# Expert blocks' attention: running maxima and shift rows made per half of the queries

### What does this kernel compute?

```python
def _L0_ffn_ref(x, ...):              # x: (4, 1024, 128), after a layernorm
    def _gqa(x, qw, qb, kw, kb, vw, vb, ow, ob):   # 16 query heads, 4 key heads, width 8
        ...
        scores = jnp.einsum('bhqd,bhkd->bhqk', q, k) / np.sqrt(HEAD_DIM).astype(np.float32)
        attn = jax.nn.softmax(scores, axis=-1)     # full rows of 1024 keys
        out = jnp.einsum('bhqk,bhkd->bhqd', attn, v)
        ...
        return out @ ow + ob
    src = x + _gqa(x, ...)
    src = _rmsnorm(src, norm1_w)
    src = src + _moe(src, gate_w, w1, w2)          # 8 experts, top 2
    return _rmsnorm(src, norm2_w)
```

### What was edited?

Row maxima and shift rows are made per half of the queries (512 of them) instead of per unit: a half has 32 reductions, one transpose and one pair of shift rows, written in eight DMAs instead of four for a whole unit, each half waiting for the one before to land. The opening section makes only the first half of unit 0; the first batch makes the second half itself, within its first nine slots. Instead of a fixed rate of 5/4 and then 4/4 pairs of maxima a slot, a slot gets maxima by a weight: 12, less a number for the kind of side work beside it, and never less than what the due time of the half asks for. They are spread up to slot 123 of 128. REST, the empty steps behind the heads' pieces, goes from 4 to 5.

```diff
-        mpart = fsb("mpart", [P, REP * NT * 2])
-        m_tok = fsb("m_tok", [P, REP * NT])
-        sh = fsb("sh", [REP * NT, F_KV, 2, P], BF16)
+        mpart = fsb("mpart", [P, 2, REP * NT])
+        m_tok = fsb("m_tok", [P, 2, REP * NT // 2])
+        sh = fsb("sh", [REP * NT // 2, F_KV, 2, 2, P], BF16)
...
-        NM = REP * NT * 2
+        NM = REP * NT
         NP = NM // 2
...
-        REST = 4
+        REST = 5
...
-        def maxima_tensor(pe, u, k, n):
-
-            p, qt, half = n // (2 * NT), n // 2 % NT, n % 2
+        def maxima_tensor(pe, u, qh, k, n):
+
+            p, qt, half = n // NT, 4 * qh + n // 2 % 4, n % 2
             i = k * NM + 2 * n
             if i + 1 >= MAX_BANKS:
                 pe.wait_ge(F["mxd"], i + 2 - MAX_BANKS)
...
                 pe.matmul(PS[:, MAX_AT + (i + r) % MAX_BANKS, :], q_op[rows, 2 * u + p, qt * P:(qt + 1) * P],
                           k_op[rows, u, half * HALF:(half + 1) * HALF], start=True, stop=True).then_inc(F["mx"], 1)
 
...
+                if n == 0 and k >= 2:
+                    dve.wait_ge(F["m"], k - 1)
+                dve.tensor_reduce(mpart[:, qh, col:col + 1], PS[:, MAX_AT + (i + r) % MAX_BANKS, :], AX,
...
+        def shift_sync(sp, u, qh, k):
+            sp.wait_ge(F["lo2"], k + 1)
             if k:
-                dve.wait_ge(F["mt"], k)
-            dve.tensor_reduce(m_tok[:, :], mpart[:, :].rearrange("p (m k) -> p m k", k=2), AX,
-                              ALU.max).then_inc(F["m"], 1)
-
-        def shift_vector(dve, u, k):
-            dve.wait_ge(F["mt"], k + 1)
-            dve.tensor_scalar(sh[:, u, 0, :], PS[0:REP * NT, 7, 0:P], -1.0, None, ALU.mult).then_inc(F["hi2"], 1)
-            dve.wait_ge(F["hi2"], k + 1)
-            dve.scalar_tensor_tensor(sh[:, u, 1, :], PS[0:REP * NT, 7, 0:P], -1.0, sh[:, u, 0, :], ALU.mult,
-                                     ALU.subtract).then_inc(F["lo2"], 1)
-
-        def shift_sync(sp, u, k):
-            sp.wait_ge(F["lo2"], k + 1)
+                sp.wait_ge(F["shl"], 16 * SHIFT_LOADS * k)
             for i in range(2):
                 for r in range(2):
                     row = TILE * r + SHIFT + i
-                    sp.dma_start(q_op[row:row + 1, 2 * u:2 * u + 2, :].rearrange("o p (j n) -> o (p j) n", n=P),
-                                 sh[2 * NT * r:2 * NT * (r + 1), u, i, :]).then_inc(F["shl"], 16)
-
-        SHIFT_LOADS = 4
+                    for p in range(2):
+                        h = (2 * r + p) * 4
+                        sp.dma_start(q_op[row:row + 1, 2 * u + p, qh * HALF:(qh + 1) * HALF]
+                                     .rearrange("o (j n) -> o j n", n=P),
+                                     sh[h:h + 4, u, qh, i, :]).then_inc(F["shl"], 16)
+
+        SHIFT_LOADS = 8
 
         LATER = 3
 
-        def maxima_plan(more):
-
-            units = F_KV if more else F_KV - 1
-            plan, done, ahead = [[] for slot in range(2 * NS)], 0, 2 * (2 * NP * 4 // AHEAD // 2)
-            for slot in range(2 * NS):
-                due = slot * AHEAD // 4 + 1 if slot < ahead // 2 else NP + 1 + (slot - ahead // 2) * PACE // 4
-                while done < min(due, NP * units):
+        def halves(tail, more):
+
+            own = [] if tail else [(0, 1)]
+            return own + [(u, qh) for u in range(1, F_KV) for qh in range(2)] + ([(0, 0), (0, 1)] if more else [])
+
+        YIELD = {"heads": 3, "turn": 2, "mix": 9, "zt": 2, "q": 9, "kv": 9, "v": 7, "source": 2, "moments": 5, "logits": 3,
+                 "gate": 4}
+        FULL = 12
+
+        def maxima_plan(tail, more):
+
+            todo, beside = halves(tail, more), pieces_by_step(tail, more)
+            last = 2 * NS - LATER - 2
+            weight = []
+            for slot in range(last + 1):
+                piece = beside[slot // 2] if slot // 2 < len(beside) else None
+                weight.append(FULL - (YIELD.get(piece[0], 0) if piece else 0))
+            total = NP * len(todo)
+            plan, done, sum_ = [[] for slot in range(2 * NS)], 0, 0
+            for slot in range(last + 1):
+                sum_ += weight[slot]
+                due = -(-total * sum_ // sum(weight))
+                for k, (u, qh) in enumerate(todo):
+                    if k < len(todo) - (2 if more else 0):
+                        wanted = 2 * (STEPS * u + NT * qh) - LATER - SLACK
+                        start = wanted - 2 * NT if k else 0
+                        if slot >= start:
+                            due = max(due, NP * k + min(NP, -(-NP * (slot + 1 - start) // (wanted - start))))
+                while done < min(due, total):
                     plan[slot].append(divmod(done, NP))
                     done += 1
                     if done % NP == 0:
                         plan[slot].append((done // NP - 1, "tokens"))
-                        plan[slot + LATER].append((done // NP - 1, "shift"))
-            assert done == NP * units
+                        plan[(slot + LATER + 1) // 2 * 2].append((done // NP - 1, "shift"))
+            assert done == total
             return plan
 
+        SLACK = 4
...
-                if st == 0 and u:
-                    pe.wait_ge(F["shl"], 16 * SHIFT_LOADS * u)
+                if st % NT == 0 and (u, st // NT) in todo[:2 * (F_KV - 1) + (0 if tail else 1)]:
+                    pe.wait_ge(F["shl"], 16 * SHIFT_LOADS * (todo.index((u, st // NT)) + 1))
...
-            shift_sync(sp, 1, 0)
+            todo = halves(tail, more)
+
+            def shifts(*which):
+                for u, qh in which:
+                    k = todo.index((u, qh)) if u or not more or not tail and qh and len(done) == 0 else len(todo) - 2 + qh
+                    shift_sync(sp, u, qh, k)
+                    done.append(k)
+
+            done = []
+            if not tail:
+                shifts((0, 1))
+            shifts((1, 0), (1, 1))
             if not more:
-                shift_sync(sp, 2, 1)
-                shift_sync(sp, 3, 2)
+                shifts((2, 0), (2, 1), (3, 0), (3, 1))
+                assert done == list(range(len(todo)))
                 return
             if not tail:
                 parts_sync(sp)
                 operands(0)
-            shift_sync(sp, 2, 1)
+            shifts((2, 0), (2, 1))
             if tail:
                 parts_sync(sp)
                 operands(0)
             else:
                 operands(1)
-            shift_sync(sp, 3, 2)
+            shifts((3, 0), (3, 1))
             if tail:
                 operands(1)
             operands(2)
-            shift_sync(sp, 0, 3)
+            shifts((0, 0), (0, 1))
             operands(3)
             operands_loaded(sp)
-            sp.wait_ge(F["shl"], 16 * SHIFT_LOADS * F_KV)
+            sp.wait_ge(F["shl"], 16 * SHIFT_LOADS * len(todo))
+            assert done == list(range(len(todo)))
 
...
-                shift_sync(sp, 0, 0)
+                shift_sync(sp, 0, 0, 0)
...
-                    maxima_vector(dve, 0, n)
-                tokens_vector(dve, 0)
-                shift_vector(dve, 0, 0)
+                    maxima_vector(dve, 0, 0, n)
+                tokens_vector(dve, 0, 0)
+                shift_vector(dve, 0, 0, 0)
```

More of the change, by code:

```diff
@@ L1177, in maxima_tensor, with shift_tensor @@
                           k_op[rows, u, half * HALF:(half + 1) * HALF], start=True, stop=True).then_inc(F["mx"], 1)
-        def shift_tensor(pe, k):
+        def shift_tensor(pe, qh, k):
             pe.wait_ge(F["m"], k + 1)
-            pe.transpose(PS[0:REP * NT, 7, 0:P], m_tok[:, :], ident[:, :]).then_inc(F["mt"], 1)
-        def maxima_vector(dve, k, n):
-            p, qt, half = n // (2 * NT), n // 2 % NT, n % 2
+            pe.transpose(PS[0:NM // 2, 7, 0:P], m_tok[:, qh, :], ident[:, :]).then_inc(F["mt"], 1)
@@ L1185, in maxima_vector @@
+        def maxima_vector(dve, qh, k, n):
+            p, half = n // NT, n % 2
             i = k * NM + 2 * n
             for r in range(2):
-                col = ((2 * r + p) * NT + qt) * 2 + half
+                col = ((2 * r + p) * 4 + n // 2 % 4) * 2 + half
                 dve.wait_ge(F["mx"], i + r + 1)
-                if n == 0 and k:
-                    dve.wait_ge(F["m"], k)
-                dve.tensor_reduce(mpart[:, col:col + 1], PS[:, MAX_AT + (i + r) % MAX_BANKS, :], AX,
+                if n == 0 and k >= 2:
+                    dve.wait_ge(F["m"], k - 1)
+                dve.tensor_reduce(mpart[:, qh, col:col + 1], PS[:, MAX_AT + (i + r) % MAX_BANKS, :], AX,
@@ L1192, in maxima_vector, with tokens_vector @@
                                   ALU.max).then_inc(F["mxd"], 1)
-        def tokens_vector(dve, k):
+        def tokens_vector(dve, qh, k):
             dve.wait_ge(F["mxd"], (k + 1) * NM)
-            if k:
-                dve.wait_ge(F["mt"], k)
-            dve.tensor_reduce(m_tok[:, :], mpart[:, :].rearrange("p (m k) -> p m k", k=2), AX,
-                              ALU.max).then_inc(F["m"], 1)
```

(48 more changed lines are left out.)

### What does the profiler show before the change?

One profiled execution on the slowest core, in us unless ns is written; L12 is line 12 of the kernel. 1 busy time (PEld: TensorE's weight loads), 2 busy tenths in 40 slices (PEclk: granted clock), 3 DMA queues, 4 the chain that ended last, 5 costly groups with the idle time before them and its releaser, 6 DMA issues.

```text
span 3914.7 us, 66992 instructions
## 1 busy us (share of the span) xinstructions
PE 3219.3 (82%) x23946; PEld 1833.1 (47%) x23946; DVE 2872.0 (73%) x8331; ACT 1914.7 (49%) x3607; POOL 835.7 (21%) x673
## 2 busy tenths in 40 slices
PE   4676766479798898987998989999579898898987
PEld 4565656222225234255676767767222225234255
DVE  4978888689884876824887878877688894876823
ACT  2332332168684775853333333333168684774852
POOL 2222222110110100000554545545110110200000
PEclk7877787689999999998999999999689999999998
DMA  2010110200000010000000000000200000010000
GB/s 62 1 33 0 33 31 3 63 18 16 6 30 8 5 32 1 2 1 30 5 1 2 1 1 1 1 1 1 63 18 17 5 30 8 5 33 1 2 1 22
DMA packets 65613, 58.04 MB, mean 15 GB/s; under 512 B 15040, under 2 KB 49152, under 8 KB 65280
## 3 DMA queue, kind: packets, MB, share of 16 engines
q1 hardware_dynamic: 65280, 53.78, 5.1%
HBM read 41.03 MB, written 12.19 MB: 14 GB/s over the span
## 4 chain that ended last, share of the span: by engine, by line
PE 58%; DVE 26%; ACT 6%; issue 5%; SPq 2%; DMA 2%; POOL 0%; PEldq 0%; DVEq 0%; another core or an unknown queue 0%; ACTq 0%; PEld 0%; POOLq 0%
DVE mpart L1191 11%; PE ps L1258 9%; PE ps L1661 6%; PE ps L1375 6%; PE ps L1633 6%; PE ps L1386 5%; PE ps L1246 5%; PE ps L1176 5%; DVE work L652 4%; PE ps L1647 3%; DVE best L649 3%; PE ps L1548 3%; ACT probs L1360 2%; PE ps L561 2%; PE ps L1552 1%
## 5 line engine op out<-in xcount | busy, mean ns | idle before, releaser
L1191 DVE TENSOR_REDUCE mpart<-ps 128x1 f32<-128x512 f32 x2048 | 1256.8, 680 | 189.9 <-PE ps L1176 177.1
L1360 ACT ACTIVATE probs<-ps 128x512 f32<-128x512 f32 x2048 | 1112.6, 597 | 439.3 <-PE ps L1246 394.1
L1258 PE MATMUL ps<-probs,v_aug 128*32 128x256 f32 x8192 | 668.1, 399 | 21.0 <-ACT attT L1352 11.6
L1176 PE MATMUL ps<-k_op,q_op 62*128 62x512 bf16 x2048 | 423.5, 410 | 166.8 <-DVE mpart L1191 129.7
L1246 PE MATMUL ps<-q_op,k_op 64*128 64x512 bf16 x2048 | 411.1, 398 | 87.2 <-SPq L150 41.0
L1686 ACT ACTIVATE c_p<-ps,c_shift 128x128 f32<-128x128 f32 (+7 forms) x256 | 189.7, 741 | 563.3 <-DVE c_shift L1722 563.2
L1424 DVE SCALAR_TENSOR_TENSOR src<-ps,wt,src 128x128 f32<-128x128 f32 x512 | 144.2, 344 | 420.0 <-PE ps L1386 420.0
L1246 PEld LDWEIGHTS ps<-q_op,k_op 64*128 64x128 bf16 x2048 | 99.0, 93 | 532.5 <-ACT probs L1360 402.6
L1777 POOL TENSOR_TENSOR c_p<-c_p,c_rec 128x128 f32<-128x128 f32 (+7 forms) x256 | 293.3, 1146 | 236.7 <-DVE c_rec L1729 236.0
L1661 PEld LDWEIGHTS ps<-c_pT,c_v 128*128 128x128 f32 x2304 | 286.3, 192 | 55.5 <-issue 55.5
L1258 PEld LDWEIGHTS ps<-probs,v_aug 128*32 128x32 f32 x8192 | 164.5, 109 | 314.5 <-issue 228.6
(11 more groups left out here) (243 smaller groups left out, 4517.1 us busy)
## 6 DMA issues: line engine op xcount, KB each, us to landing
q_op<-q_dram SPq DMA_DIRECT2D x384, 32.0 KB
v_win<-v_dram SPq DMA_DIRECT2D x32, 320.0 KB, 7.2
q_dram<-q_part SPq DMA_DIRECT2D x24, 256.0 KB, 2.1
k_op<-k_dram SPq DMA_DIRECT2D x64, 48.0 KB
v_dram<-v_tok SPq DMA_DIRECT2D x4, 512.0 KB, 3.4
f_w<-in_L_ffn_w SPq DMA_DIRECT2D x2, 1024.0 KB
k_op<-k_dram SPq DMA_DIRECT2D x64, 32.0 KB
q_op<-sh SPq DMA_DIRECT2D x128, 4.0 KB, 1.8
```

The lines of the kernel that those rows point to most:

```text
L1176: pe.matmul(PS[:, MAX_AT + (i + r) % MAX_BANKS, :], q_op[rows, 2 * u + p, qt * P:(qt + 1) * P], k_op[rows, u, half * HALF:(half + 1) * HAL ...
L1191: dve.tensor_reduce(mpart[:, col:col + 1], PS[:, MAX_AT + (i + r) % MAX_BANKS, :], AX, ALU.max).then_inc(F["mxd"], 1)
L1258: ins = pe.matmul(PS[32 * h:32 * h + 32, 6, cols], v_aug[:, kt, u, :], probs[:, g % 2, h, cols], start=(kt == 0 and part == 0), stop=(kt = ...
L1360: act.activation(probs[:, g % 2, h, :], PS[:, i % SCORE_BANKS, :], ACT.Exp, scale=scale).then_inc(F["p"], 1)
```

### How fast was the old version?

| | |
|---|---|
| median time | 3908.29 us |
| profiled execution's own time | 3917.19 us |
| its span | 3914.7 us |
| TensorE matmul busy | 3219.3 us (82%) |
| VectorE busy | 2872.0 us (73%) |
| ScalarE busy | 1914.7 us (49%) |
| maxima reductions on VectorE | 2048, 1256.8 us |
| share of the chain that ended last: VectorE, TensorE | 26%, 58% |

### Did it help?

New time over old: 1.0236, so slower.

The changed kernel takes 4006.54 us (median of four, 3999.49 to 4014.95) against 3909.84 us before on the same chip: ratio 1.0236, interval 1.0218 to 1.0253. It is slower by 97 us where 74 us less was forecast. The profiled execution is the fastest of the four (3999.49 us, span 3997.7 us), so the traces stand only 83 us apart.

The account below looks back on a forecast made before the run. It took VectorE and three PSUM banks to bound the opening, near-level engines the batches, ScalarE and TensorE the last batch. Per block -22 + 8 - 10 - 13 = -37 us, both blocks -74: 3834 us, range 3780 to 3885.

Parts of the forecast that it names:

- The opening, 22 us less a block: Opening section of each experts block: 32 reductions moved out at 0.70 us each, 22 us less a block.
- The first batch, 8 us more: First attention batch of each block: 32 maxima moved in, 19 us more VectorE work, booked as 8 us more.
- better spreading: First batch: spreading the maxima better gives back part of the 19 us of added VectorE work, leaving 8 us booked.
- The second and third batch, 5 us less each: Middle batches: 29 of 200 us lack VectorE work; keeping maxima off side-work slots gives perhaps 5 us each.
- The last batch, 13 us less: Last batch of each block: 192 maxima spread over both its parts, 180 us instead of 193, 13 us less.
- The doubled shift transfers ... should stay hidden: Shift-row transfers: eight small ones a half, one half after another, claimed to stay hidden.
- strongest way to the slower side: Half starts: late shift rows make TensorE wait 2 us at some 56, 112 us, about 3946 us; chance of slower 0.05.
- The price of a reduction: Inside a batch: ten reductions take 6.01 us on VectorE, 0.60 us each.

### Why was the prediction wrong?

The forecast was 3834 us, 74 us faster; the change is 97 us slower. The main cause is that most of the stretches into which the maxima were moved and spread had no VectorE time left. A bare half of a batch, 16 slots without side work and with 16 pairs of maxima (two score products and two reductions each), took 19.30 us in the kernel before with VectorE busy 19.19; with the 20 pairs that the change puts there it takes 24.60 us with VectorE busy 24.50. TensorE's clock was granted in full in both. Between kernels that are alike in all else (whole units in both, or halves in both) four pairs more in such a half cost 4.6 us on the mean, about their whole price of two reductions of 0.60 us each. This was shown alone: the kernel before, undivided, with nothing altered but the rate in the first batch of each block (20 pairs instead of 16 in four halves, the total the same) became 41 us slower, and those halves took 24.3 to 24.9 us.

It is not the only cause. The traces stand 83 us apart, and comparing a stretch in two runs that differ there in one thing, or nearly, divides them, as an estimate, into these parts (us):

```
16 pairs more in the first batch, at full price         +43
spread in the second and third batch                    +31
shift rows that land too late                           +36
the division itself (small VectorE steps, transfers)    +24
spread to slot 123: gap behind the first batch           +4
the shorter opening                                     -37
spread in the last batch, with its rows in time         -16
```

They add up to 85; the same stretch with the same plan differs by up to 4.5 us between runs. Late rows are the largest single repair, but the pairs on full stretches, 43 and 31 us, weigh more.

Step by step:

- **The opening, 22 us less a block: nearly right.** The first batches start 18.8 and 17.9 us sooner. Its 32 reductions end in 22.15 us where 64 took 44.42; in the first block 2.4 us of that go to the eight row transfers instead of four (TensorE idles 7.42 us before the first score product, 5.04 before) and 1.1 us to a later start.
- **The first batch, 8 us more: a step that failed.** It is 26.1 and 33.4 us longer. The added work was put at 19 us rightly, but better spreading was to give 11 of it back, a term without a working, and there was no room: of the 134 us late in the batch that the forecast read, VectorE was not busy for 16, but 8.5 of these lie behind the batch and 5.0 in its last half, and a bare half in the middle had 0.1 to 0.3. Two runs with halves and with the rows in time price it: with the opening making both halves and the batch at the old rate, 128 pairs, the batch took 177.5 and 178.7 us; with 144 pairs, 198.8 and 200.3. So 16 pairs cost 21.3 and 21.6 us, more than the shorter opening brought. The rest is late rows (4.4 and 8.0 us) and the division (0.5 and 3.8).
- **The second and third batch, 5 us less each: wrong in direction.** They are 8.7 to 10.5 us longer. Three pairs fewer in each of the first two halves, beside the heads' pieces and behind them, did bring 2.4 to 3.9 us each. But six fewer in the half with the projections brought nothing (27.9 to 28.5 us): 7.0 of the 29 us of 200 without VectorE work lie there, and VectorE does not bound it. The last two, bare halves lost 5.3 and 4.5 us to the pairs moved there; the rest of the loss lies in three halves between, where side work came two slots later or one pair was added, and which of the two it was stays open. With the old rate and the old place of the side work put back in these batches alone the kernel fell by 34 us, and they returned to 196.8 to 198.9 us.
- **The last batch, 13 us less: right in kind, too large, and then hidden.** It is 7.0 and 6.4 us longer. With the shift rows made four slots sooner it takes 175.0 and 174.4 us against 178.5 and 181.2 before, and against 183.1 and 182.5 in a kernel with halves at the old rate: spreading alone gains 8.1 us a block, since its bare halves had room. The 193 us from which the forecast took its 13 were a window around the attention, which itself took 178.5.
- **"The doubled shift transfers ... should stay hidden": wrong.** A half's eight transfers take 4.88 us to issue, and the last lands 1.03 us after that; the plan leaves about 4.8 us. TensorE waits at nine half starts a block, 16.5 us in the first block. Making the rows sooner brought 35 us over the whole kernel. The forecast's strongest way to the slower side had named this mechanism, with 56 starts of 2 us; it came at 18 starts of 1.8 us on the mean.
- **Missing in the forecast: the halves themselves.** Twice as many transposes and small VectorE steps, 0.75 us a half, fall on the engine that is full, 47.2 us in all instead of 24.8. The division alone, with old rates and a full opening, made the kernel 1.0081 of before, 32 us, some 11 of them in front of the blocks, where that kernel writes two sets of eight rows and the change one; 13.8 and 10.0 us lay in the blocks.

The half with the projections in the second batch, before (length, busy PE, PEld, DVE, ACT, POOL, then clock and DMA):

```profile
1067.60:1095.50 27.90, 24.62 (x219) 7.22 (x215) 20.89 (x37) 21.34 (x41) 4.78 (x4) 1.00 0.01 2
```

and after, with VectorE at half its time and no gain:

```profile
1074.20:1102.70 28.50, 23.68 (x207) 7.10 (x205) 13.64 (x24) 20.44 (x40) 4.54 (x4) 1.00 0.01 2
```

The price of a reduction itself was right, 0.60 us in a row (26 in 15.50 us). The Trainium skill, "VectorE: DVE Perf Modes", section "The perf-mode tier table (the rule you actually need)", lists tensor_reduce with the 1x mode only; an estimate from that page's 0.96 GHz is 512 / 0.96 = 533 ns for these rows, and the trace lies above it with 0.60 us.

Both repairs together, the rows sooner and the old rate in the middle batches, leave 1.0064 of the time before, so their effects add. What stays is the first batch, 200.3 us against 177.1 and 174.9, dearer than the opening's gain, and the steps of the halves.

### What carries over to other kernels?

Read the room for work by stretch and not by stage: a batch whose VectorE is busy 171 of 200 us can consist of full halves and of halves that another chain bounds, and then spreading evenly moves work from where it costs little to where it costs its full price. When two engines are level, as 1.2 us of reductions on VectorE and 1.1 us of work on ScalarE a slot were here (19.19 and 17.72 us in a bare half of 16 slots), the rate on that stretch is a limit and not a choice. Making a step finer doubled its small fixed parts here, on the full engine (24.8 to 47.2 us) and in the transfer queue (2.44 to 4.88 us a set), so the lead time has to be set anew from issue times and landing.

### What did the runs show of the hardware?

A 1 KB row transfer on SyncE's queue cost 0.57 us of issue with 0.04 us between two, so eight in a row took 4.88 us, against 2.44 us for four of 4 KB before: the number of transfers counted, not their bytes. The last landed 1.60 us after its issue began, 1.03 us after it ended. The Trainium skill, "DMA: Bandwidth & Descriptors", section "Anatomy of one DMA — SWDGE (gpsimd) path", puts the fixed cost of a transfer on that path at about 2.0 us, most of it the receipt of the write; the 1.60 us here, on SyncE's path, are of that order and somewhat below it.

Crowded maxima at the start of the first batch stood together with TensorE's lower clock. The first half of the first batch, with the same 23 pairs in both blocks, took 35.88 us in the first block and 39.67 in the second:

```profile
779.59:815.47 35.88, 27.16 (x201) 6.72 (x202) 30.57 (x64) 17.79 (x34) 8.38 (x7) 0.79 0.00 1
2872.86:2912.53 39.67, 31.14 (x202) 6.73 (x203) 31.23 (x64) 17.80 (x34) 8.37 (x7) 0.65 0.00 1
```

VectorE's work is nearly the same in both; the granted clock is 0.79 and 0.65. In the opening, where TensorE was busy some 0.9 us of each 2 and then idle for 7.42, the clock stood at the lower of its two levels (0.50, 1.2 GHz). It rose to the full 2.4 GHz about 15 us into this half in the first block and 28 us in the second, TensorE having been busy 1.98 and 2.02 us of the last 2; in the kernel before it rose about 8 us into this half of the second block, which took 28.15 us with 19 pairs. So of the 7.3 us by which the second block's first batch lost more than the first's, about 5 lie in this half. With the shift rows made sooner it has 27 pairs and took 42.46 us at a clock of 0.70 and 43.96 at 0.64; how much of the growth is the pairs and how much the clock stays open.
